# Exponentials and products of a second head moved one place forward in a hand-ordered attention pass

## The chip, the cores and the metric

One core of a Trainium2 chip runs the whole program. The metric is the device time of one execution in microseconds (us); the runs shown take the median of several executions. TensorE (PE in the profile, PEld for its weight loads), VectorE (DVE), ScalarE (ACT), GpSimd (POOL) and SyncE (SP, which here only issues transfers) run side by side, each in the order of its own program, and wait for one another on semaphores.

## What is computed

For four sequences of 512 tokens with 512 features, the reference takes

```
x = x + attn(cond(x, side, side, w, u, c), W_qkvz, W_ba, conv_w, ..., W_out)
x = x + ffn(cond2(x, side, side, w2, u2, c), weight, bias)
```

`cond` and `cond2` are two-sided scans with decay over time, gated by a sigmoid of x; `ffn` is one matrix product with binarized weights. Nearly all the time goes to `attn`, a gated delta rule over 32 value heads (16 pairs that share a query and a key head), worked in chunks of 64 tokens in the reference:

```
g = cumsum(g); decay = where(tril, exp(g[:, None] - g[None, :]), 0)
M = where(stril, (k * beta) @ k.T * decay, 0)
T = solve_triangular(eye + M, eye, lower=True)
v_c = T @ (v * beta);  k_cumdecay = T @ (k * beta * exp(g))
# then, chunk by chunk, with a state of 128 x 128 per head:
attn = (q @ k.T) * decay;  v_new = v_c - k_cumdecay @ state
out = (q * exp(g)) @ state + attn @ v_new
state = state * exp(g_last) + (k * exp(g_last - g)).T @ v_new
```

## The kernel before, in words

There are three phases: the first scan (`mix_phase`), attention (`attention_phase`) and the last product (`ffn_phase`). The change is in attention alone.

**Passes.** Attention has 64 iterations, 16 head pairs by 4 sequences, with chunks of 128 tokens, so 4 chunks and 2 heads (`h`) in each. They are pipelined over 66 passes: in one pass every engine works on iteration l (its projections of queries and keys, its decays and its matrix B), on m = l - 1 (its values, the inverse of its matrix) and on n = l - 2 (the walk over the chunks and the output). At the start and end some of the three are missing. `LOOP` calls an engine's `body` once per pass.

**The order inside a pass** is written out by hand. For ScalarE and VectorE it is a loop over slots k = 0 to 19. The walk over the chunks and the convolutions are in slots 0 to 8. In slots 9 to 19 eleven products (jobs 0 to 10, job = k - 9) build the inverse by doubling; each is made for head 0 and head 1, with four matmuls of 128x128 a head, into the PSUM banks `lane`. A product of a head waits until the one before it of the same head was taken out of `lane`: by VectorE for jobs 4, 6, 7, 9 and 10 (`finish_product`, an add into `pinv`, `slot` or `pair`), and by ScalarE for the others (a copy, line 998). Between the products TensorE has other work in its order: `out_half(j, h)`, one matmul with float32 operands, stands behind products 3 to 6 (one each), behind product 7 (two), and behind products 8 and 9 (one each).

**Decays and B.** `mask_gates` on GpSimd prepares the tile `gb`. ScalarE turns it into the decays in place: `exp_decay(l, h)`, four exps of 128x128 a head (line 944), for head 0 in slot 12 and for head 1 in slot 14, there with `exp_small` (lines 968, 969) behind it. At the top of a slot the copy of that slot's product comes first. In slot 14 that is product 5's. `b_matrix(l, h)` on VectorE multiplies key products, a column and the decays into `pair` (line 1171, four operations a head; head 0 has one more ahead of them), for head 0 in slot 13 and for head 1 in slot 15. Slot 15 has `finish_product` of product 6 ahead of it, and `add_out(n, 0)` (line 1216) behind it; slot 16 begins with `finish_product` of product 7.

**Who waits for B.** GpSimd's `off_blocks` makes `lower` (line 1295) of each head as soon as its part of B is there. SyncE's `gather_blocks` waits for both heads and sends the diagonal blocks off; GpSimd inverts them, and they come back for the next pass's product 0. In every fourth pass ScalarE has `mix_inverse` (lines 958 to 961, two table loads) in slot 15; the next thing it does for the products is the copy of product 8 in slot 17.

Of the kernel before, what the change touches and what calls it, by code (L numbers as in the profile page):

```python
# [17 lines left out]
CH = 128  # L18
# [457 lines left out]
def attention_phase(nc, ctx, t):  # L476

    with ExitStack() as c:
# [419 lines left out]
        @block.scalar  # L898
        def _(act):
            a = nc.scalar.activation  # L900
            W = lambda name, v: act.wait_ge(S[name], v)

            def tap0(kind, it, i):
                act.drain()
                if i == 0:
                    W(kind + "_cols_ready", it + 1)
                W(kind + "_full", 2 * it + i + 1)
                weights = cwqk if kind == "qk" else cwv
                a(cacc[:, i, :], PROJ_BANK[kind][i][:, :], ACT.Copy, scale=weights[:, i, 3:4]).then_inc(S[kind + "_tap0_ready"], 1)  # L909

            def silu(kind, it, i, dst):
                W(kind + "_conv_done", 2 * it + i + 1)
                a(dst, cacc[:, i, :], ACT.Silu).then_inc(S[kind + "_ready"], 1)

            def silu_z(m, i, q):
                W("z_full", 2 * m + i + 1)
                a(gate_z[q][:, i, :], PROJ_BANK["z"][i][:, :], ACT.Silu).then_inc(S["z_ready"], 1)

            def scale_u(n, ch, p):
                W("u_full", 4 * n + ch + 1)  # L920
                for h in range(HPG):
                    ins = a(uvec[:, h, :], rb[:, sl(h, HD)], ACT.Copy, scale=sm2[p]["cpos"][:, ch, h:h + 1])  # L922
                ins.then_inc(S["u_ready"], 1)

            def squares_out(n, ch):
                act.drain()
                W("o_ready", 4 * n + ch + 1)
                for h in range(HPG):
                    if h:
                        act.drain()  # L930
                    ins = a(junk[:, :], oraw[:, ch, h, :], ACT.Square, accum_out=sm["oss"][:, ch, h:h + 1])  # L931
                ins.then_inc(S["ss_ready"], 1)

            def query_squares(l):
                W("qtok_full", l + 1)
                a(sq[:, 0, :], x1[:, :], ACT.Square).then_inc(S["squares_ready"], 1)

            def exp_decay(l, h):
                W("gneg_ready", l + 1)
                if l > 0:  # L940
                    W("attn_ready", 2 * l)
                W("masked", 2 * l + h + 1)
                for ch in range(NCH):
                    ins = a(decay[:, h, ch, :], gb[:, h, sl(ch, CH)], ACT.Exp, bias=sm["gneg"][:, ch, h:h + 1])
                ins.then_inc(S["decay_ready"], 1)

            def mix_exps(u, k, b):
                W("mix_clipped", u + 1)
                a(mix_e[:, :, :], mix_e[:, :, :], ACT.Exp).then_inc(S["mix_exp_ready"], 1)

            def mix_scale(u, k, b):
                W("mix_back_ready", u + 1)
                a(mix_e[:, 0, :], mix_e[:, 0, :], ACT.Copy, scale=t["omd"][:, 1, k, b:b + 1])
                a(mix_q[:, :], mix_q[:, :], ACT.Copy, scale=t["omd"][:, 1, k, b:b + 1]).then_inc(S["mix_scaled_ready"], 1)

            def mix_inverse(u, k, b):
                W("mix_den_ready", u + 1)
                a(mix_e[:, 0, :], mix_e[:, 0, :], ACT.Ln)
                a(mix_q[:, :], mix_q[:, :], ACT.Copy, scale=t["scale"][:, b:b + 1])
                act.drain()  # L960
                a(mix_e[:, 0, :], mix_e[:, 0, :], ACT.Exp, scale=-1.0).then_inc(S["mix_inverse_ready"], 1)

            def load_input(b):
                nc.scalar.dma_start(xs[b % 2][:, :, :, :].bitcast(F32), t["mix_dram"][b]).then_inc(S[f"xs{b % 2}_in"], 16)

            def exp_small(l, p):
                W("sk_ready", l + 1)
                a(sm2[p]["edec"][:, :, :], sm["edd"][:, :, :], ACT.Exp)
                a(sm2[p]["egl"][:, :, :], glast[:, :, :], ACT.Exp).then_inc(S["exps_ready"], 1)

            def copy_ktok(m, q):
                W("ktok_full", m + 1)
                for ch in range(NCH):
                    for h in range(HPG):
                        ins = a(ktok[:, ch, h, :], rc[:, sl(ch, HD)], ACT.Copy, scale=sm2[q]["edec"][:, ch, h:h + 1])
                ins.then_inc(S["ktok_ready"], 1)

            def copy_vtok(m):
                W("irk_ready", m + 1)
                for half, bank in ((0, ra), (1, rb)):  # L980
                    W("vtok_full", 2 * m + half + 1)
                    for j in range(2):
                        ch = 2 * half + j
                        ins = a(vtok[:, ch, :, :].rearrange("p h e -> p (h e)"), bank[:, sl(j, 256)], ACT.Copy, scale=irk[:, ch:ch + 1])
                    ins.then_inc(S["vtok_ready"], 1)

            def body(l, m, n, b):
                L, A, B, p = l is not None, m is not None, n is not None, b % 2
                q = 1 - p
                if B:  # L990
                    scale_u(n, 0, p)
                for k in range(SLOTS):
                    job = k - FIRST
                    if A and job >= 0 and job not in ADDED:

                        for h in range(HPG):
                            act.wait_ge(prod_full[h], JOBS * m + job + 1)
                            a(DEST[job][:, h, :, :].rearrange("p c s -> p (c s)"), lane[h][:, :], ACT.Copy).then_inc(copied[h], 1)  # L998
                    if B and k in (1, 3, 5):
                        scale_u(n, (k + 1) // 2, p)  # L1000
                    if B and k in (1, 3, 5, 7):
                        squares_out(n, (k - 1) // 2)
                    if A:
                        if k == 0:
                            tap0("v", m, 0)
                        elif k == 1:
                            tap0("v", m, 1)
                        elif k == 3:
                            silu("v", m, 0, vT[:, 0, :])
                        elif k == 5:  # L1010
                            silu("v", m, 1, vT[:, 1, :])
                    if L:
                        if k == 4:
                            tap0("qk", l, 0)
                        elif k == 6:
                            tap0("qk", l, 1)
                        elif k == 7:
                            if B:
                                W("kq_full", 3 * n + 3)
                            silu("qk", l, 0, qkT2[p][:, 1, :])  # L1020
                        elif k == 8:
                            silu("qk", l, 1, qkT2[p][:, 0, :])
                        elif k == 10:
                            query_squares(l)
                        elif k == 12:
                            exp_decay(l, 0)
                        elif k == 14:
                            exp_decay(l, 1)
                            exp_small(l, p)
                    if A:  # L1030
                        if k == 8:
                            copy_ktok(m, q)
                            silu_z(m, 0, q)
                        elif k == 9:
                            copy_vtok(m)
                        elif k == 11:
                            silu_z(m, 1, q)
                            if L and 0 < l < ITERS - 1:
                                load_input((b + 1) % BATCH)
                    if L and k == 15:  # L1040
                        if b == 0:
                            mix_exps(*mix_unit(l))
                        elif b == 1:
                            mix_scale(*mix_unit(l))
                        elif b == 3:
                            mix_inverse(*mix_unit(l))

            s0, s1, s2 = slot
            DEST = [s0, s1, s2, lower, pinv, s0, pinv, pinv, s1, s2, None]
            LOOP(act, body)  # L1050


        @block.vector
        def _(dve):
# [163 lines left out]
            def body(l, m, n, b):  # L1218
# [8 lines left out]
                for k in range(SLOTS):  # L1227
# [27 lines left out]
                    if L:  # L1255
# [18 lines left out]
                            small(l, p)  # L1274
                        elif k == 13:
                            b_matrix(l, 0, p)
                        elif k == 15:
                            b_matrix(l, 1, p)
                    if B and k in (15, 16, 17):
                        add_out(n, {15: 0, 16: 1, 17: 2}[k])  # L1280
# [307 lines left out]
```

## Time and profile before

| | |
|---|---|
| Median of 3 runs | 3442.65 us (3435.81 to 3442.66) |
| The profiled execution | 3442.66 us, of which the span from first to last instruction is 3440.2 us |
| Busy share of PE / PEld / DVE / ACT / POOL | 93% / 74% / 73% / 58% / 46% |
| Mean granted clock of TensorE | 0.985 |

The busy share is that of time in which at least one instruction of an engine is in flight. A matmul's end is modelled, and matmuls overlap, so the starts say more than the lengths. In the views below, a row merges neighbouring instructions of a line; "x8" is their count, and the bracket at the end gives the idle time of the engine just before, with what ended it ("issue" is none that the profile shows).

### The profile page before, as it was taken

How to read it: one execution, taken by the hardware profiler on the slowest of the kernel's cores; microseconds unless marked ns; L12 is line 12 of the kernel's file. 1: busy time of each engine (PE TensorE's matmuls, PEld its weight loads, DVE VectorE, ACT ScalarE, POOL GpSimd, SP SyncE). 2: the span in 40 equal slices, each digit the busy share in tenths (PEclk: the TensorE clock that was granted, in tenths of full speed). 3: DMA queues.
4: the chain of work that ended last, by engine and by line, in shares of the span. 5: the costliest groups of instructions: out<-in, count | busy, mean ns of one | idle time of the engine just before them, and what ended most of it. 6: DMA issues, size and time to landing. Idle time of an engine off the chain costs nothing. (4 is left out here: it accounts for less than half of the span.)

```text
span 3440.2 us, 57288 instructions
## 1 busy us (share of the span) xinstructions
PE 3198.9 (93%) x18210; PEld 2536.0 (74%) x18210; DVE 2510.4 (73%) x5351; ACT 1980.4 (58%) x4826; POOL 1584.7 (46%) x2825
## 2 busy tenths in 40 slices
PE   0249999999999999999999999999999999999977
PEld 0238787787877878778877878778787788878753
DVE  7756777777777777777777777777777777777743
ACT  6725665566555665556655666555655566555631
POOL 7643545444454445444454545444454535454310
PEclk9989999999999999999999999999999999999978
DMA  3322222222222322222222222222222222232102
GB/s 112 127 60 74 83 82 59 83 84 74 70 78 82 87 78 61 83 85 71 82 65 83 87 77 75 72 82 75 77 65 83 86 77 88 59 83 80 41 7 110
DMA packets 295389, 265.67 MB, mean 77 GB/s; under 512 B 221584, under 2 KB 250384, under 8 KB 285840
## 3 DMA queue, kind: packets, MB, share of 16 engines
q1 hardware_dynamic: 286160, 131.99, 15.6%
q10 hardware_dynamic: 8928, 130.03, 10.2%
q8 instruction: 145, 2.38, 0.3%
q14 instruction: 156, 1.28, 0.1%
HBM read 232.30 MB, written 29.62 MB: 76 GB/s over the span
## 5 line engine op out<-in xcount | busy, mean ns | idle before, releaser
L689 PE MATMUL x<-xs,w_high 128*128 128x512 f32 x3072 | 1054.3, 424 | 24.0 <-POOL w_low L1336 13.5
L922 ACT ACTIVATE uvec<-rb,cpos 128x128 f32<-128x128 f32 x512 | 160.0, 364 | 856.6 <-PE rb L709 856.6
L689 PE MATMUL x<-xs,w_low 128*128 128x512 f32 x1536 | 609.0, 396 | 0.0
L689 PEld LDWEIGHTS x<-xs,w_high 128*128 128x128 f32 x3072 | 525.8, 191 | 87.8 <-POOL w_low L1336 14.0
L998 ACT ACTIVATE slot<-lane 128x512 fp32r<-128x512 f32 x640 | 364.5, 649 | 147.7 <-PE lane L813 147.7
L1319 POOL TENSOR_TENSOR block_step<-block_in 64x14 f32<-64x14 f32 (+6 forms) x896 | 229.6, 256 | 341.6 <-DMA block_in<-blocks_dram 220.3
L689 PEld LDWEIGHTS x<-xs,w_low 128*128 128x128 f32 x1536 | 289.8, 189 | 66.4
L1295 POOL TENSOR_TENSOR lower<-bt,offdiag 128x512 fp32r<-128x512 f32 x128 | 163.3, 1276 | 366.1 <-DVE bt L1171 361.5
L1078 DVE SCALAR_TENSOR_TENSOR cacc<-x,cwv,cacc 128x511 f32<-128x511 f32 (+2 forms) x384 | 281.7, 747 | 38.3 <-ACT cacc L909 3.5
L1078 DVE SCALAR_TENSOR_TENSOR cacc<-x,cwqk,cacc 128x511 f32<-128x511 f32 (+2 forms) x384 | 281.2, 746 | 27.1 <-ACT cacc L909 5.9
L1321 POOL TENSOR_TENSOR block_in<-block_in,block_step 64x14 f32<-64x14 f32 (+6 forms) x896 | 237.3, 265 | 131.1 <-issue 5.9
L1376 POOL TENSOR_TENSOR rstd<-rarg,powers 128x8 f32<-128x8 f32 x64 | 106.0, 1656 | 409.7 <-DVE rarg L1115 409.7
L778 PE MATMUL x<-vT,w_out 128*128 128x512 f32 x512 | 278.4, 627 | 0.9 <-DVE vT L1159 0.9
L813 PE MATMUL lane<-pinv,slot 128*128 128x128 f32 x1536 | 270.8, 319 | 1.2 <-ACT slot L998 0.9
L813 PEld LDWEIGHTS lane<-pinv,slot 128*128 128x128 f32 x1536 | 203.0, 193 | 92.2 <-issue 59.2
L1104 DVE SCALAR_TENSOR_TENSOR wvec<-ra,egn,vtok 128x128 f32<-128x128 f32 x384 | 117.0, 346 | 174.0 <-PE ra L698 174.0
L1388 POOL TENSOR_TENSOR irk<-skt,powers 128x4 f32<-128x4 f32 x64 | 64.5, 1008 | 355.1 <-PE x L689 338.7
L1187 DVE TENSOR_TENSOR pinv<-lane,pinv 128x512 fp32r<-128x512 f32 x256 | 164.6, 684 | 27.2 <-PE lane L813 27.2
L931 ACT ACTIVATE junk<-oraw 128x128 f32<-128x128 f32 x512 | 159.1, 311 | 40.7 <-issue 2.1
L1153 DVE TENSOR_TENSOR oraw<-oraw,rstd 128x1024 f32<-128x1024 f32 x64 | 129.0, 2015 | 61.2 <-POOL rstd L1376 61.2
L1309 POOL TENSOR_TENSOR gb<-gb,causal 128x512 f32<-128x512 f32 x128 | 164.5, 1285 | 18.5
L1189 DVE TENSOR_TENSOR slot<-lane,slot 128x512 fp32r<-128x512 f32 x128 | 88.6, 692 | 108.6 <-PE lane L813 108.6
(230 smaller groups left out, 7458.4 us busy)
## 6 DMA issues: line engine op xcount, KB each, us to landing
xs<-mix_dram ACTq DMA_DIRECT2D x62, 2048.0 KB, 7.7
gb<-cum_dram SPq DMA_DIRECT2D x128, 256.0 KB, 4.2
w_in<-in_w_qkvz SPq DMA_DIRECT2D x48, 512.0 KB, 4.1
w_out<-in_w_out SPq DMA_DIRECT2D x16, 512.0 KB, 5.8
blocks_dram<-bt SPq DMA_DIRECT2D x512, 8.0 KB, 1.5
inverse_dram<-block_out SPq DMA_DIRECT2D x64, 128.0 KB, 2.2
inv<-inverse_dram SPq DMA_DIRECT2D x512, 16.0 KB, 1.9
xacc<-in_x SPq DMA_DIRECT2D x4, 1024.0 KB, 10.8
```

The source lines that it names most:

```text
L689: ins = mm(PROJ_BANK[kind][i][:, :], w, x, start=(k == 0 and j == 0), stop=(k == KC - 1 and j == 2))
L778: ins = mm(OUT_BANK[j][:, :], w_out[:, h, sl(j, P)], hT[:, h, :], start=(h == 0), stop=(h == HPG - 1))
L813: ins = mm(lane[h][:, sl(ch, CH)], a, b, start=True, stop=True)
L922: ins = a(uvec[:, h, :], rb[:, sl(h, HD)], ACT.Copy, scale=sm2[p]["cpos"][:, ch, h:h + 1])
L931: ins = a(junk[:, :], oraw[:, ch, h, :], ACT.Square, accum_out=sm["oss"][:, ch, h:h + 1])
L998: a(DEST[job][:, h, :, :].rearrange("p c s -> p (c s)"), lane[h][:, :], ACT.Copy).then_inc(copied[h], 1)
L1078: ins = v.scalar_tensor_tensor(out=cacc[:, i, j:SEQ], in0=PROJ_BANK[kind][i][:, 0:SEQ - j], scalar=weights[:, i, 3 - j:4 - j], in1=cacc[:, ...
L1187: ins = v.tensor_tensor(pinv[:, h, :, :], made, pinv[:, h, :, :], ALU.add)
L1295: ins = g.tensor_tensor(lower[:, h, :, :], pair[p][:, h, :, :], t["offdiag"][:, :].unsqueeze(1).to_broadcast([P, NCH, CH]), ALU.mult)
L1309: g.tensor_tensor(x, x, t["causal"][:, :].unsqueeze(1).to_broadcast([P, NCH, CH]), ALU.add).then_inc(S["masked"], 1)
L1319: g.tensor_tensor(step, block_in[:, 0:i, i:i + 1].to_broadcast(shape), block_in[:, i:i + 1, i + 1:BLK].to_broadcast(shape), ALU.mult)
L1321: g.tensor_tensor(block_in[:, 0:i, i + 1:BLK], block_in[:, 0:i, i + 1:BLK], step, ALU.add)
```

## The change

Head 1's exps follow head 0's in slot 12, `exp_small` goes to slot 13 (which has no copy), and head 1's part of B goes from slot 15 to slot 14 (which has no add). The first hunk is in ScalarE's helper, the second in its slot list, the third in VectorE's slot list.

```diff
-            def exp_decay(l, h):
+            def exp_decay(l):
                 W("gneg_ready", l + 1)
                 if l > 0:
                     W("attn_ready", 2 * l)
-                W("masked", 2 * l + h + 1)
-                for ch in range(NCH):
-                    ins = a(decay[:, h, ch, :], gb[:, h, sl(ch, CH)], ACT.Exp, bias=sm["gneg"][:, ch, h:h + 1])
-                ins.then_inc(S["decay_ready"], 1)
+                for h in range(HPG):
+                    W("masked", 2 * l + h + 1)
+                    for ch in range(NCH):
+                        ins = a(decay[:, h, ch, :], gb[:, h, sl(ch, CH)], ACT.Exp, bias=sm["gneg"][:, ch, h:h + 1])
+                    ins.then_inc(S["decay_ready"], 1)
...
                         elif k == 12:
-                            exp_decay(l, 0)
-                        elif k == 14:
-                            exp_decay(l, 1)
+                            exp_decay(l)
+                        elif k == 13:
                             exp_small(l, p)
...
                         elif k == 13:
                             b_matrix(l, 0, p)
-                        elif k == 15:
+                        elif k == 14:
                             b_matrix(l, 1, p)
```

## Rows read from the trace of the kernel before

**Rows 1.** The page's busy shares, and the granted clock in 40 slices.

```profile
PE 3198.9 (93%) x18210; PEld 2536.0 (74%) x18210; DVE 2510.4 (73%) x5351; ACT 1980.4 (58%) x4826; POOL 1584.7 (46%) x2825
...
PEclk9989999999999999999999999999999999999978
```

**Rows 2.** Waits of the weight loads: us in total, times, longest.

```profile
PEld lane L813 <- DVE pinv L1187: 47.2, 126, 0.7
PEld lane L813 <- ACT slot L998: 41.4, 127, 1.1
```

**Rows 3.** Timeline of weight loads in one pass, products 6 to 8: start, us.

```profile
1670.00 0.86 PEld L813 LDWEIGHTS lane<-pinv,slot 128*128 128x128 f32 x7 [0.24 <-issue]
...
1671.76 0.86 PEld L813 LDWEIGHTS lane<-pinv,slot 128*128 128x128 f32 x7 [0.23 <-issue]
...
1673.08 0.19 PEld L778 LDWEIGHTS ra<-vT,w_out 128*128 128x128 f32 x1 [0.24 <-issue]
1673.51 0.19 PEld L778 LDWEIGHTS ra<-vT,w_out 128*128 128x128 f32 x1 [0.24 <-issue]
1674.18 1.12 PEld L813 LDWEIGHTS lane<-identr,pinv 128*128 128x128 f32 x8 [0.49 <-DVE pinv L1187]
```

**Rows 4.** Timeline of matmuls, product 0 of two neighbouring passes.

```profile
1655.80 1.09 PE L813 MATMUL lane<-inv,lower 128*128 128x128 f32 x8
...
1703.87 1.09 PE L813 MATMUL lane<-inv,lower 128*128 128x128 f32 x8
```

**Rows 5.** Timeline of ScalarE, slots 12 to 14 of that pass.

```profile
1666.41 1.28 ACT L944 ACT_TABLE_LOAD   x1
1667.71 1.28 ACT L944 ACTIVATE gb<-gb,gneg 128x128 f32<-128x128 f32 x4
1668.89 1.05 ACT L998 ACTIVATE slot<-lane 128x512 fp32r<-128x512 f32 x2
1669.85 1.27 ACT L944 ACTIVATE gb<-gb,gneg 128x128 f32<-128x128 f32 x4
```

**Rows 6.** Timeline of the first pass with products: copy, then next product's load.

```profile
263.85 1.09 ACT L998 ACTIVATE slot<-lane 128x512 fp32r<-128x512 f32 x2 [1.52 <-PE lane L813]
...
264.50 0.41 PEld L813 LDWEIGHTS lane<-slot 128*128 128x128 f32 x3
```

**Rows 7.** Timeline of the first pass of all (l = 0), which has no products.

```profile
220.94 2.44 ACT L944 ACTIVATE gb<-gb,gneg 128x128 f32<-128x128 f32 x8
...
222.46 3.20 DVE L1171 SCALAR_TENSOR_TENSOR bt<-cacc,cneg,gb 128x128 f32<-128x128 f32 x8
...
223.49 1.04 ACT L949 ACTIVATE mix_e<-mix_e 128x1024 f32<-128x1024 f32 x1
223.68 1.30 POOL L1295 TENSOR_TENSOR lower<-bt,offdiag 128x512 fp32r<-128x512 f32 x1 [1.81 <-DVE bt L1171]
225.58 0.68 DVE L1177 TENSOR_TENSOR attn<-rc,gb 128x512 f32<-128x512 f32 x1
```

**Rows 8.** Timeline of VectorE and GpSimd in the pass of rows 3.

```profile
1669.05 1.14 DVE L1171 SCALAR_TENSOR_TENSOR bt<-cacc,cneg,gb 128x128 f32<-128x128 f32 x4
1670.27 1.27 POOL L1295 TENSOR_TENSOR lower<-bt,offdiag 128x512 fp32r<-128x512 f32 x1 [4.31 <-DVE bt L1171]
1670.60 1.29 DVE L1187 TENSOR_TENSOR pinv<-lane,pinv 128x512 fp32r<-128x512 f32 x2 [0.40 <-PE lane L813]
...
1671.80 1.13 DVE L1171 SCALAR_TENSOR_TENSOR bt<-cacc,cneg,gb 128x128 f32<-128x128 f32 x4
1672.85 0.68 DVE L1216 TENSOR_TENSOR xacc<-xacc,x 128x512 f32<-128x512 f32 x1
...
1673.45 1.28 DVE L1187 TENSOR_TENSOR pinv<-lane,pinv 128x512 fp32r<-128x512 f32 x2
```

**Rows 9.** Weight loads in a pass with `mix_inverse`: `out_half`, then product 9.

```profile
1338.25 0.30 PEld L778 LDWEIGHTS rb<-vT,w_out 128*128 128x128 f32 x2
1339.41 0.74 PEld L813 LDWEIGHTS lane<-slot,bt 128*128 128x128 f32 x6 [0.85 <-ACT slot L998]
```

## The prediction

> **What bounds the kernel now.** I began with the page's busy shares: TensorE's matmuls stand at 93% [rows 1]. That could be modelled ends, so I read the waits of its weight loads: over the whole kernel the products wait 126 times for VectorE's `pinv` add and 127 times for ScalarE's `slot` copy, but only 47.2 and 41.4 us in all, much of it queue spacing (the "0.24" that stands before loads that wait for nothing) [rows 2]. The question is how near this chain is to costing time.
>
> The weight loads of one pass answer it [rows 3]. A product has eight loads; the first goes ahead while the matmuls before it still run, and from the second on they come as the array gets free, 0.11 apart (seven in 0.86). The second load of product 6 stands at 1670.00, of product 7 at 1671.76. The 1.75 us between are eight matmuls at 0.11 (0.89) and one `out_half` of two passes at 0.43 (0.86; the pass pitch is 1673.08 to 1673.51). So the array has no hole there, in a pass of 1703.87 - 1655.80 = 48.07 us [rows 4]. TensorE's in-order stream sets the time in this stretch, and the copies and adds are hidden, as long as they are not later than now by more than a small slack.
>
> That slack for product 6: it needs the copy of product 5, head 0, which starts on ScalarE at 1668.89 [rows 5]. In the first pass with products, where no `out_half` covers, copy to first load takes 263.85 to 264.50, that is 0.65 [rows 6], and the second load would be 0.11 later. Counted back from 1670.00, the copy may start at 1670.00 - 0.11 - 0.65 = 1669.24. The slack is 0.35 us.
>
> What stands before that copy on ScalarE? A table load, then four exps of head 0 from 1667.71, and the copy right behind them with no idle [rows 5]. So the engine runs flat out into this copy, and whatever is put in front of it moves it one for one.
>
> **The change, part by part.** Two instruction groups move on ScalarE, one on VectorE; none is added or removed, and no DMA's issuer changes. It acts in the 63 passes that have both a current iteration l and an older m (66 passes, less the first and the last two).
>
> *Head 1's exps and `exp_small` go ahead of the copy of product 5.* The first pass (l = 0, no products) already runs this order in the kernel before: eight exps from 220.94, the two small ones, and the next operation at 223.49, 2.55 later [rows 7]. So the copy will start at 1667.71 + 2.55 = 1670.26 instead of 1668.89, 1.37 late. Less the slack of 0.35, product 6's second load goes from 1670.00 to 1671.02: **+1.02 us**. Where they stood (from 1669.85 on [rows 5]) they cost nothing: ScalarE then waited for products. Nothing covers them in the new place, since TensorE's next instruction is product 6 itself.
>
> *`b_matrix` of head 1 goes ahead of the add of product 6.* The add now starts 0.60 after product 6's second load (1670.00 to 1670.60 [rows 3, 8]), so it would be ready at 1671.62. `b_matrix(1)` can start when head 1's exps end, about 1667.71 + 2.44 = 1670.15 [rows 5, 7], and takes 1.13 [rows 8]: alone it would end before and be free. But GpSimd starts its `lower` for head 0 at 1670.27, right behind `b_matrix(0)` [rows 8], and the two would now overlap. The first pass shows this overlap: eight of `b_matrix`'s operations take 3.20 there against 1.14 + 1.13 in a steady pass, and VectorE's next operation starts 225.58 - 223.68 = 1.90 after GpSimd's `lower` [rows 7]. I take that, as it is the same order of the same operations: the add of product 6 starts at 1670.27 + 1.90 = 1672.17, 0.55 later than it would be ready. The bounds for this term are nothing, if the overlap costs nothing, and 0.26 more, one more of the four operations (1.14 over four, less overlap), if GpSimd gets in first.
>
> Add to first load takes 0.73 (1673.45 to 1674.18 [rows 3, 8]). So product 7's second load comes at 1672.17 + 0.73 + 0.11 = 1673.01, against 1671.76: **+1.25 in all so far**, where an unhindered product 7 would be at 1671.02 + 1.75 = 1672.77. Head 1's add follows 0.60 behind head 0's, but its loads are due only 0.45 behind (four at 0.11): **another 0.15**. At product 8 the shift is 1.40.
>
> *What is won back.* Now `b_matrix(1)` and `add_out(0)` hold product 7's add until 1673.45 [rows 8], and product 8 shows a wait of 0.49 [rows 3]. That looks like the gain of the change, but most is cover: the last out pass starts 0.43 after 1673.51, at 1673.94, and runs to 1674.37, so head 0 loses nothing. Head 1's add ends at 1673.45 + 1.28 = 1674.73, and its load at about 1674.78 is due at 1674.37 + 0.33 = 1674.70. **-0.08 us** per pass goes. After the change that add starts after 1672.17 + 1.20 + 0.60 = 1673.97 while product 8 is due at 1673.01 + 0.15 + 2.61 = 1675.77, so this wait is gone.
> In every fourth pass (16) ScalarE's `mix_inverse` holds the copy of product 8: TensorE waits 0.85 for it, and from the `out_half` load to product 9's is 1339.41 - 1338.25 = 1.16, where two passes at 0.43 are 0.86 [rows 9]. `mix_inverse` starts behind the same ScalarE work as now, and TensorE comes 1.4 later, so these 0.30 vanish: 16 x 0.30 = **-5 us** in all.
>
> *Nothing else moves the end.* SyncE's gather and GpSimd's `lower` of head 1 wait for `b_matrix(1)` and come earlier, relative to the stream; their result is for the next pass, and the view of rows 2 lists no wait of a product for a DMA. The next exps wait on TensorE's chain and shift along with it. What follows product 10 is again TensorE in order, so no hole takes up a shift.
>
> Sum: 63 x (1.40 - 0.08) = 83, less 5: +78 us. The profiled execution took 3442.66 us (span 3440.2), the median of the runs is 3442.65, so both bases are the same: **3442.7 + 78 = 3521 us**, +2.3%.
>
> **The rivals.**
> *No collision between VectorE and GpSimd* (17%): `b_matrix(1)` then lies wholly in VectorE's wait, and only ScalarE's lateness is left: 63 x (1.02 - 0.08) - 5 = 54, so 3497 us. For it: 0.55 hangs on which operation starts when, by hundredths. Against it: the first pass, with the same order, paid it.
> *GpSimd starts first* (10%): head 1's first operation is ready at about 1670.15 plus a semaphore's delay, GpSimd starts at 1670.27; in the first pass VectorE was ahead. If it is behind, 0.26 more per pass: 3521 + 16 = 3537 us. The page "SBUF — State Buffer" of the Trainium skill (section "SBUF: two separate sides") has this as a lock: whichever of a VectorE operation with two SBUF inputs and a GpSimd operation starts first has the shared ports for its whole length, and the other blocks. By that rule the sum is 3521 us if VectorE is first and 3537 us if GpSimd is; the trace agrees as far as one `b_matrix` group in the first pass shows.
> *Faster* (5%): if the copy of product 5 were not held up. Then only the gains count: 63 x 0.08 + 5 = 10, so 3433 us. It decides from a copy start of 1669.24 on, so the eight exps would have to begin by 1669.24 - 2.55 = 1666.69, before the 1.28 us table load that starts at 1666.41 is over [rows 5]. Only a table load that went away could give that, and there is just the one, for the first exps, which need it in either order; the second group of exps has none before it now.
> *No change* (4%): a later wait of TensorE takes up the shift. The waits listed for products are for ScalarE and VectorE work that itself follows TensorE [rows 2], so I see none that could.
> *A lower clock* (4%): the holes in TensorE's work grow from about 0.1 to 1.5 us in 48. The granted clock is full in the middle slices [rows 1] and low only at the start and end, where the engine has far longer holes. One pass in ten at half clock would add more than 100 us.
> The forecast itself gets 55%, and 5% go to a shift outside these cases on the slow side.
>
> **How the numbers follow.** Predicted 3521 us. The range 3491 to 3544 takes in the rivals at 3497 and 3537 with a few us at each side; with the forecast's own spread (3511 to 3531) that holds 82%. Within 0.2% (7 us) counts as no change: faster 5%, same 4%, slower 91%.
>
> **What would show it.** On ScalarE eight exps and the two small ones in a row, then the copy of product 5 about 2.55 after the first exp; before product 6's first load a wait for `slot` of about 1 us. One `b_matrix` operation of head 1 of about 1.3 us beside GpSimd's `lower`. Product 6 to 7 at 2.0 instead of 1.75. Product 8 without a wait for `pinv`, and no wait of product 9 for `mix_inverse`. A pass of about 49.4 us instead of 48.1. It would be wrong if product 6's wait stays under 0.4, or if the pass gets longer by much more than 1.3: then a queue I hold to be free is not.

## The result, and the profile after

| | before | after |
|---|---|---|
| Median, us (5 runs each) | 3442.65 (3435.81 to 3446.3) | 3521.08 (3519.41 to 3523.88) |
| The profiled execution, us | 3442.66 | 3524.28 |
| Its span, us | 3440.2 | 3522.4 |

The ratio is 1.023, with a 95% interval of 1.0216 to 1.0245: the change makes the kernel 2.3% slower. The medians differ by 78.4 us, the profiled executions by 81.6, the spans by 82.2.

The page's busy shares and granted clock of the kernel after, for [rows 1]:

```profile
PE 3234.7 (92%) x18210; PEld 2530.5 (72%) x18210; DVE 2579.0 (73%) x5351; ACT 1979.9 (56%) x4826; POOL 1592.4 (45%) x2825
...
PEclk9989999999999999999999999999999999999978
```

The numbers of instructions and the clock are the same. From this view one would learn nearly nothing: TensorE goes from 93% to 92%. The one thing in it is that VectorE does the same 5351 instructions in 68.6 us more.

The waits of the weight loads in the kernel after (total us, times, longest), for [rows 2]:

```profile
PEld lane L813 <- ACT slot L999: 113.4, 127, 2.0
...
PEld rb L709 <- DVE wvec L1104: 89.1, 192, 1.4
...
PEld ra L697 <- DVE state L1091: 58.3, 128, 1.2
PEld lane L813 <- DVE pinv L1187: 56.0, 64, 1.2
```

The products' waits for ScalarE's copy grew by 72.0 us, those for VectorE's add by 8.8 while their count fell from 126 to 64: the small wait of product 8 has gone, and one of 0.89 stands at product 7. The sum, 80.8, is near the whole loss, though these waits hold queue spacing too; the steps below divide it exactly. (ScalarE's lines stand one lower in the file than before, so `slot` is now copied by line 999.)

The weight loads of one steady pass of the kernel after, products 5, 6, 7 and 8, for [rows 3]:

```profile
1704.62 0.86 PEld L813 LDWEIGHTS lane<-slot,lower 128*128 128x128 f32 x7 [0.23 <-issue]
...
1707.25 1.00 PEld L813 LDWEIGHTS lane<-pinv,slot 128*128 128x128 f32 x8 [1.55 <-ACT slot L999]
...
1709.37 1.12 PEld L813 LDWEIGHTS lane<-pinv,slot 128*128 128x128 f32 x8 [0.89 <-DVE pinv L1187]
...
1711.81 0.19 PEld L813 LDWEIGHTS lane<-identr,pinv 128*128 128x128 f32 x1 [0.24 <-issue]
1712.24 0.86 PEld L813 LDWEIGHTS lane<-identr,pinv 128*128 128x128 f32 x7 [0.24 <-issue]
```

Read by the second load of each product, as the prediction did: a group of x8 holds the first load too, so its second load is 0.11 behind its start. That gives 1704.62, 1707.36, 1709.48 and 1712.24, or steps of 2.74, 2.12 and 2.76 where the kernel before has 1.75, 1.75 and 2.61.

ScalarE, VectorE and GpSimd in the same pass, for [rows 5] and [rows 8]:

```profile
1702.78 1.28 ACT L945 ACT_TABLE_LOAD   x1
1704.08 2.45 ACT L945 ACTIVATE gb<-gb,gneg 128x128 f32<-128x128 f32 x8
1705.42 3.29 DVE L1171 SCALAR_TENSOR_TENSOR bt<-cacc,cneg,gb 128x128 f32<-128x128 f32 x8
1706.43 0.19 ACT L969 ACTIVATE edec<-edd 128x8 f32<-128x8 f32 x1
1706.53 0.19 ACT L970 ACTIVATE egl<-glast 128x8 f32<-128x8 f32 x1
1706.63 1.05 ACT L999 ACTIVATE slot<-lane 128x512 fp32r<-128x512 f32 x2
1706.64 1.40 POOL L1295 TENSOR_TENSOR lower<-bt,offdiag 128x512 fp32r<-128x512 f32 x1 [4.31 <-DVE bt L1171]
1708.64 1.27 DVE L1187 TENSOR_TENSOR pinv<-lane,pinv 128x512 fp32r<-128x512 f32 x2
1708.79 1.28 POOL L1295 TENSOR_TENSOR lower<-bt,offdiag 128x512 fp32r<-128x512 f32 x1 [0.75 <-DVE bt L1171]
```

Eight exps and the two small ones stand in a row, and the copy starts 1706.63 - 1704.08 = 2.55 after the first. VectorE's eight operations of `b_matrix` take 3.29 us instead of 1.14 + 1.13, and the add of product 6 starts right behind them without any idle.

One line's instructions in that pass, VectorE's `b_matrix` (shortest, median and longest, ns):

```profile
L1171 DVE SCALAR_TENSOR_TENSOR bt<-cacc,cneg,gb x8: 339/344/1367, 1705.4 to 1708.4; 128x128 f32<-128x128 f32 x8
```

One of the eight takes four times the median: it is head 1's second, which starts at 1706.83, while GpSimd's `lower` runs. The same view of the kernel before, for its first pass (where the two overlap) and for the pass of [rows 8] (where they do not):

```profile
L1171 DVE SCALAR_TENSOR_TENSOR bt<-cacc,cneg,gb x8: 339/347/1355, 222.5 to 225.3; 128x128 f32<-128x128 f32 x8
...
L1171 DVE SCALAR_TENSOR_TENSOR bt<-cacc,cneg,gb x8: 340/345/352, 1669.1 to 1672.6; 128x128 f32<-128x128 f32 x8
```

Product 0 of two neighbouring passes of the kernel after, for [rows 4]:

```profile
1692.19 1.09 PE L813 MATMUL lane<-inv,lower 128*128 128x128 f32 x8
...
1741.65 1.09 PE L813 MATMUL lane<-inv,lower 128*128 128x128 f32 x8
```

A pass is 49.46 us, where it was 48.07. Over all passes the mean went from 48.15 to 49.49, 1.34 us more, and 63 times that is 84.

### The profile page after: what moved, and what is told of

It reads as the page before. It is cut to its first block and busy times, and to the rows that moved or that the text cites. A ratio compares the mean times of both kernels' runs of the same rounds, so it can differ in the third digit from the quotient of the medians.

```text
span 3522.4 us, 57224 instructions
## 1 busy us (share of the span) xinstructions
PE 3234.7 (92%) x18210; PEld 2530.5 (72%) x18210; DVE 2579.0 (73%) x5351; ACT 1979.9 (56%) x4826; POOL 1592.4 (45%) x2825
## 3 DMA queue, kind: packets, MB, share of 16 engines
q14 instruction: 155, 1.27, 0.1%
## 5 line engine op out<-in xcount | busy, mean ns | idle before, releaser
L1295 POOL TENSOR_TENSOR lower<-bt,offdiag 128x512 fp32r<-128x512 f32 x128 | 171.0, 1336 | 321.5 <-DVE bt L1171 321.5
L813 PE MATMUL lane<-pinv,slot 128*128 128x128 f32 x1536 | 246.3, 299 | 50.9 <-ACT slot L999 46.6
L1171 DVE SCALAR_TENSOR_TENSOR bt<-cacc,cneg,gb 128x128 f32<-128x128 f32 x512 | 210.5, 472 | 5.6 <-ACT gb L945 0.9
```

The costliest lines, as they stand in the source:

```text
L813: ins = mm(lane[h][:, sl(ch, CH)], a, b, start=True, stop=True)
L1171: ins = v.scalar_tensor_tensor(out=pair[p][:, h, ch, :], in0=kks[:, ch, :], scalar=sm["cneg"][:, ch, h:h + 1], in1=decay[:, h, ch, :], op0 ...
L1295: ins = g.tensor_tensor(lower[:, h, :, :], pair[p][:, h, :, :], t["offdiag"][:, :].unsqueeze(1).to_broadcast([P, NCH, CH]), ALU.mult)
```

## The experiments

Each ran on one chip with runs of the kernel before in the same job; "+58" means against their median (3438.0 us for the first four, 3434.25 for the next four, 3437.22 for the last two). Where an expectation gives a time on the scale of 3442.7, compare its distance from that with the distance measured here.

**ScalarE's half alone.** The kernel after, with `b_matrix(1)` back in slot 15:

```diff
-                        elif k == 14:
+                        elif k == 15:
                             b_matrix(l, 1, p)
```

> The changed kernel with b_matrix of head 1 back in slot 15: ScalarE's half of the change alone. Theory (late copy plus collision): product 6 is shifted by 1.02 us per pass, product 7 follows at 1.75 again, product 8 keeps its old 0.08 of waiting, the mix_inverse passes get their 0.30 back: 3442.7 + 63 x 1.02 - 5 = 3502 us. Rival A (the late copy is the whole cost, the order on VectorE costs nothing): 3521 us as for the whole change. Rival B (only VectorE's order costs, ScalarE's copy is hidden): 3443 us.

Measured: 3496.35 us (3494.14 to 3496.45), ratio 1.0167 (1.0151 to 1.0182), +58. Weight loads of products 5 to 8:

```profile
1694.89 0.86 PEld L813 LDWEIGHTS lane<-slot,lower 128*128 128x128 f32 x7 [0.23 <-issue]
...
1697.53 1.00 PEld L813 LDWEIGHTS lane<-pinv,slot 128*128 128x128 f32 x8 [1.55 <-ACT slot L999]
...
1699.42 0.86 PEld L813 LDWEIGHTS lane<-pinv,slot 128*128 128x128 f32 x7 [0.24 <-issue]
...
1701.81 1.12 PEld L813 LDWEIGHTS lane<-identr,pinv 128*128 128x128 f32 x8 [0.45 <-DVE pinv L1187]
```

The wait of 1.55 for the copy is there as in the kernel after, the wait at product 7 is gone (step 1.79), and the small wait of product 8 is back, now 0.45. The expectation was +59. So ScalarE's order alone costs about three quarters of the loss.

**VectorE's half alone.** The kernel before, with `b_matrix(1)` in slot 14, while head 1's exps stay behind the copy:

```diff
-                        elif k == 15:
+                        elif k == 14:
                             b_matrix(l, 1, p)
```

> The kernel before with b_matrix of head 1 in slot 14: VectorE's half alone, while head 1's exps stay behind the copy of product 5. Theory: the add of product 6 now waits behind b_matrix(1), which waits for exps that end 1671.12 in the pass shown; its first operation also meets GpSimd's lower until 1671.54; the add starts about 1672.40 instead of 1670.60, product 7's second load at 1673.24 instead of 1671.76, +1.48, and 0.15 for head 1, less 0.08 and the mix_inverse passes: +1.47 x 63 = 93, 3536 us. Rival (VectorE's half is harmless by itself and only ScalarE's costs): 3443 us.

Measured: 3531.67 us (3528.06 to 3537.16), ratio 1.0272 (1.0254 to 1.029), +94. VectorE in one pass:

```profile
1710.48 1.14 DVE L1171 SCALAR_TENSOR_TENSOR bt<-cacc,cneg,gb 128x128 f32<-128x128 f32 x4
1712.58 1.33 DVE L1171 SCALAR_TENSOR_TENSOR bt<-cacc,cneg,gb 128x128 f32<-128x128 f32 x4 [0.96 <-ACT gb L944]
1713.84 1.27 DVE L1187 TENSOR_TENSOR pinv<-lane,pinv 128x512 fp32r<-128x512 f32 x2
```

and its weight loads of products 6 and 7:

```profile
1711.43 0.86 PEld L813 LDWEIGHTS lane<-pinv,slot 128*128 128x128 f32 x7 [0.24 <-issue]
...
1714.56 1.12 PEld L813 LDWEIGHTS lane<-pinv,slot 128*128 128x128 f32 x8 [2.05 <-DVE pinv L1187]
```

VectorE stands idle 0.96 for exps of head 1 that come late, with product 6's add queued behind. Half of the change costs more than all of it. The halves, +58 and +94, do not add to +78: with the exps early VectorE no longer waits for data, and since product 6 is late by 1.0 then, the add may be that much later before it costs more.

**No collision.** The kernel after, with GpSimd's `lower` of head 0 waiting until B of both heads is there, so that it does not run beside `b_matrix(1)`:

```diff
-                    pool.wait_ge(S["b_ready"], 2 * l + h + 1)
+                    pool.wait_ge(S["b_ready"], 2 * l + 2)
```

> The changed kernel, but GpSimd's lower of head 0 waits until both heads' parts of B are written, so it no longer runs beside b_matrix of head 1. Theory: the four operations of head 1 take 1.13 us again and lie in VectorE's wait; left is ScalarE's lateness less what was won back, 63 x (1.02 - 0.08) - 5 = 54, 3497 us. Rival A (the collision costs nothing on the way that sets the end): 3521 us, unchanged. Rival C (GpSimd's later start costs in its turn, as its block inversion ends later): above 3521 us.

Measured: 3492.01 us (3489.79 to 3497.86), ratio 1.0158 (1.0141 to 1.0176), +54. VectorE and GpSimd in one pass:

```profile
1692.83 2.27 DVE L1171 SCALAR_TENSOR_TENSOR bt<-cacc,cneg,gb 128x128 f32<-128x128 f32 x8
1695.18 2.51 POOL L1295 TENSOR_TENSOR lower<-bt,offdiag 128x512 fp32r<-128x512 f32 x2 [5.44 <-DVE bt L1171]
1695.36 1.29 DVE L1187 TENSOR_TENSOR pinv<-lane,pinv 128x512 fp32r<-128x512 f32 x2 [0.26 <-PE lane L813]
```

The eight operations take 2.27 instead of 3.29, and the add now waits for TensorE instead of the other way round. Steps of the products are 2.74, 1.79 and 2.61. The collision is worth the difference to the kernel after: by the ratios 0.0072 of 3440 us, 25 us, in a part of the kernel where no instruction was added.

**ScalarE's two small ones behind the copy.** The kernel after, with `exp_small` in slot 14, so the copy starts 0.2 us sooner:

```diff
-                        elif k == 13:
+                        elif k == 14:
                             exp_small(l, p)
```

> The changed kernel with exp_small back behind the copy of product 5, so that copy starts 0.20 us earlier. Theory: product 6 starts 0.20 earlier but its add is held by VectorE's b_matrix(1) and its collision until the same moment, so product 7 and the time stay as in the change: 3521 us, within 3 us. Rival (the costs simply add, every 0.1 us of ScalarE ahead of the copy counts): 63 x 0.20 = 13 less, 3508 us.

Measured: 3518.8 us (3517.81 to 3523.61), ratio 1.0236 (1.0219 to 1.0253), no gain over the kernel after. Weight loads of products 5 to 7:

```profile
1708.27 0.86 PEld L813 LDWEIGHTS lane<-slot,lower 128*128 128x128 f32 x7 [0.23 <-issue]
...
1710.70 1.00 PEld L813 LDWEIGHTS lane<-pinv,slot 128*128 128x128 f32 x8 [1.35 <-ACT slot L999]
...
1713.02 1.12 PEld L813 LDWEIGHTS lane<-pinv,slot 128*128 128x128 f32 x8 [1.09 <-DVE pinv L1187]
```

The expectation's rival, 13 us less, lies outside the interval. The wait moved by 0.20 from product 6 to product 7: 1.35 + 1.09 = 2.44 here, 1.55 + 0.89 = 2.44 after. Two late things on one chain give the later of the two, not their sum, and at product 7 the collision is the later one.

**The slack of 0.35, measured.** The kernel before, with one, then two, of head 1's exps ahead of the copy:

```diff
+            EARLY = 1          # second kernel: 2
...
-                for ch in range(NCH):
+                for ch in range(h * EARLY, NCH):
...
+                if h == 0:
+                    W("masked", 2 * l + 2)
+                    for ch in range(EARLY):
+                        a(decay[:, 1, ch, :], gb[:, 1, sl(ch, CH)], ACT.Exp, bias=sm["gneg"][:, ch, 1:2])
```

> The kernel before, with one of head 1's four exps (0.29 us) moved ahead of the copy of product 5. Theory: 0.29 lies within the slack of 0.35, so product 6 stays where it is and the time is that of before, within 3 us. Rival (no slack, each 0.29 counts): 63 x 0.29 = 18 us more.

> The kernel before, with two of head 1's four exps (0.585 us) moved ahead of the copy of product 5. Theory: 0.585 - 0.35 = 0.235 beyond the slack, 63 x 0.235 = 15 us, less up to 4 us that the mix_inverse passes get back: 11 us more than before. Rival (no slack): 37 us more; rival (slack of a whole copy or more): no change.

Measured: with one, 3434.23 us, ratio 1.000 (0.9991 to 1.0009), nothing. With two, 3447.92 us (3441.96 to 3456.19), ratio 1.0044 (1.0031 to 1.0057), +14. Weight loads of products 5 and 6 with two exps early:

```profile
1671.22 0.86 PEld L813 LDWEIGHTS lane<-slot,lower 128*128 128x128 f32 x7 [0.23 <-issue]
...
1673.08 1.00 PEld L813 LDWEIGHTS lane<-pinv,slot 128*128 128x128 f32 x8 [0.77 <-ACT slot L1004]
```

The step is 1673.19 - 1671.22 = 1.97, 0.22 more than 1.75, in 63 passes 14 us. Products 8 and 9 get a part of that back, so the mean pass of this trace is 48.31 us where the kernel before has 48.15, 10 us in all. That is close to the 11 expected; the medians' 14 has an interval of 11 to 20. The first 0.29 us of lateness was free, and of the second 0.22 came through, which puts the slack at 0.585 - 0.22 = 0.36. The slack that the prediction counted back from three rows is real.

**What the small waits are worth.** The kernel before, with `add_out(0)` moved from between the adds of products 6 and 7 to behind the latter, and `mix_inverse` parted so that its last exp no longer holds product 8's copy:

```diff
-                    if B and k in (15, 16, 17):
-                        add_out(n, {15: 0, 16: 1, 17: 2}[k])
+                    if B and k == 16:
+                        add_out(n, 0)
+                        add_out(n, 1)
+                    elif B and k == 17:
+                        add_out(n, 2)
...
+                    if L and k == 17 and b == 3:
+                        mix_inverse_exp(*mix_unit(l))
```

> The kernel before with the two small holes of its products removed without moving the exps: add_out(0) behind the add of product 7 instead of ahead of it, and the second half of mix_inverse behind the copy of product 8. Theory: product 8 no longer waits for head 1's add (63 x 0.08 = 5 us) and product 9 no longer for ScalarE in 16 passes (16 x 0.30 = 5 us): 10 us less than before, 0.3%. Rival (GpSimd's inversion, which then waits for the later mix_inverse, becomes late for the next pass): no gain or a loss.

Measured: 3424.09 us (3423.46 to 3425.94), ratio 0.9971 (0.996 to 0.9982), -10. Product 8's loads follow as in a full stream:

```profile
1667.59 0.86 PEld L813 LDWEIGHTS lane<-pinv,slot 128*128 128x128 f32 x7 [0.23 <-issue]
...
1669.77 0.19 PEld L813 LDWEIGHTS lane<-identr,pinv 128*128 128x128 f32 x1 [0.24 <-issue]
1670.20 0.86 PEld L813 LDWEIGHTS lane<-identr,pinv 128*128 128x128 f32 x7 [0.24 <-issue]
```

This is all that stands behind the 0.49 that the kernel before shows at product 8 and the 0.85 at product 9: 63 x 0.08 + 16 x 0.30 = 10 us, as the prediction had it, and no more.

**Where the real holes are.** The waits after show two larger ones, 89.1 us for `wvec` and 58.3 us for `state`; the kernel before has 89.3 and 58.7. Both are in the walk over the chunks, where each step goes round TensorE, VectorE and ScalarE, and TensorE fills its waits with projections. A projection is twelve matmuls. Three of the six in a pass are issued as 3, 3 and 6 around a step; this kernel issues them as 4, 4 and 4. The other three, issued as 6 and 6, become 8 and 4 by the same edit (one of them stands ahead of the walk's first step, the others behind the walk):

```diff
-            def proj_quarter(kind, i, k, m, n, l, p):
+            def proj_third(kind, i, c, m, n, l, p):
...
+                for q in range(4 * c, 4 * c + 4):
+                    k, j = q // 3, q % 3
...
-                proj("v", 0, 2, 3)
+                proj("v", 0, 2)
...
```

> The kernel before with each projection issued as 4 + 4 + 4 matmuls around the walk over the chunks instead of 3 + 3 + 6. The weight loads of lines 697 and 709 waited 58.7 + 21.1 + 89.3 us, about 0.22 each beyond the queue spacing. Theory: TensorE fills those two waits with one matmul more (0.23) each and takes them from a place with about 0.5 to spare, up to 1.2 us a pass, 75 us less; but VectorE's own order (three conv taps between the walk's steps) stands at about 5.5 us a step too, so probably only the first step gains, 28 us less than before. Rival (the waits are the distance of the engines' chain, not of TensorE's filling): no change.

Measured: 3383.33 us (3382.85 to 3387.61), ratio 0.9854 (0.9841 to 0.9868), -51. The waits of its weight loads:

```profile
PEld ra L698 <- DVE state L1092: 49.0, 128, 1.2
...
PEld rb L710 <- DVE wvec L1105: 44.9, 192, 1.1
...
PEld rc L721 <- ACT uvec L923: 31.5, 129, 0.9
```

The wait for `wvec` is halved. What the three as 8 and 4 do to the time was not measured apart; the two halves of the last one stand behind products 0 and 2, where the step after product 0 grew by 0.46 us and the one after product 2 shrank by as much. I had called -28 the likely size; the sign was right, the size too small. VectorE in one step shows what is left:

```profile
1714.83 0.61 DVE L1105 SCALAR_TENSOR_TENSOR wvec<-ra,egn,vtok 128x128 f32<-128x128 f32 x2 [0.89 <-PE ra L699]
...
1716.28 2.23 DVE L1079 SCALAR_TENSOR_TENSOR cacc<-x,cwv,cacc 128x509 f32<-128x509 f32 x3
1718.42 0.34 DVE L1092 SCALAR_TENSOR_TENSOR state<-state,egl,rc 128x128 f32<-128x128 f32 x1
```

VectorE is idle 0.89 before `wvec`, then runs three convolution taps straight into `state`, which is due.

**A tap moved into that idle time.** As the last kernel, with the third tap between `outputs` and `deltas` in slots 2 and 4 instead of behind both (slot 6, which the diff also writes anew, has no `deltas` and keeps its order):

```diff
+                    if B and k in (0, 2, 4, 6):
+                        outputs(n, k // 2, p)
+                    if A and k in (2, 4):
+                        conv_tap("v", m, k // 2 - 1, 3)
+                    if L and k == 6:
+                        conv_tap("qk", l, 0, 3)
...
+                        if k in (0, 2, 4):
+                            deltas(n, k // 2 + 1, p)
```

> The projection in thirds, and the third conv tap of each half moved on VectorE into its wait between the state's update and the delta of the next chunk. Theory: VectorE's order was the limit of the second and third step of the walk; its wait of about 0.9 us takes the tap of 0.67, so these steps shorten as well, by up to 0.3 each: 20 to 40 us less than the thirds alone, about 3355 on the scale where before is 3434. Rival (TensorE, not VectorE, is now the limit): the same as the thirds alone, 3383 us; rival (the tap runs into the delta's time and lengthens the chain): more than 3383 us.

Measured: 3358.39 us (3351.07 to 3360.01), ratio 0.9759 (0.9744 to 0.9774), -79. Between the two ratios lie 0.0095 of 3437 us, 33 us, between the spans (3381.1 and 3358.2) 23, and by the mean pass (47.35 and 46.86) 30. VectorE in a step:

```profile
1699.37 0.42 DVE L1099 TENSOR_TENSOR oraw<-rc,oq 128x256 f32<-128x256 f32 x1
1699.88 0.75 DVE L1079 SCALAR_TENSOR_TENSOR cacc<-x,cwv,cacc 128x509 f32<-128x509 f32 x1
1700.67 0.61 DVE L1105 SCALAR_TENSOR_TENSOR wvec<-ra,egn,vtok 128x128 f32<-128x128 f32 x2
...
1703.96 0.61 DVE L1092 SCALAR_TENSOR_TENSOR state<-state,egl,rc 128x128 f32<-128x128 f32 x2 [0.31 <-PE rc L723]
```

The tap lies where the idle time was, and `state` now waits for TensorE, not for VectorE.

**All that helped, together.** The last kernel with the edits of the one before the projections (adds and `mix_inverse`), and nothing of the change:

> The version of e9 with the two small holes of the products removed as in e7. Theory: they are in another stretch of the pass, so the 10 us add up: 10 less than e9. Rival (the wait for the later mix_inverse or the later add of head 1 now falls on a shorter pass, so something becomes late): less than 10, or nothing.

Measured: 3350.3 us (3348.62 to 3352.76), ratio 0.9744 (0.9731 to 0.9758), span 3349.2, -87. It is 2.6% faster than the kernel before. The expectation was 10 us less than the last kernel; the medians give 8, though the two intervals overlap, and the mean pass is 0.14 us shorter, 9 us in all.

## Why the prediction was right, and which term was off

The time (3521.08 measured, 3521 predicted) is closer than the working deserves. The terms, by the median steps between products over all passes (for `mix_inverse`, by what is left of the mean):

| Term, us per pass | predicted | measured |
|---|---|---|
| Product 6 waits for the copy | 1.02 | 0.99 |
| Product 7 waits for the add behind `b_matrix(1)` | 0.23 | 0.37 |
| Head 1's add | 0.15 | 0.15 |
| Product 8's wait goes | -0.08 | -0.08 |
| `mix_inverse` (16 passes at 0.30) | -0.08 | -0.08 |

**The copy.** Right to a few hundredths: 2.55 from first exp to copy, and a slack of 0.35 that the kernels with one and two exps early bracket. That ScalarE ran without idle into the copy was the row that decided the sign.

**The collision, the term that was mis-sized.** The step was right, and the rival at 3497 did not come about: the kernel without the collision measured +54, which is what that rival said, and the kernel after +78. But the prediction took 1.90 from the start of `lower` to VectorE's next operation [rows 7]; here it is 1708.64 - 1706.64 = 2.00. The 0.10 shows in GpSimd's own operation: it takes 1.40 here, 1.30 in the first pass and 1.28 when it meets nothing (the second `lower` of the same pass). It started at 1706.64, while VectorE's first operation of head 1 ran (1706.56 to 1706.91), took about 0.12 longer than alone, and then VectorE's second took 1.37 instead of 0.34. In the first pass it started 0.16 behind that first operation, in the steady passes 0.08 (median). Counted from VectorE's first operation of head 1 instead of from `lower`, the two passes agree: 2.07 us to VectorE's next work there, 2.08 here (median). So the stretch was right and the point it was counted from was not. The rest of the 0.14 is that product 6's second load comes 0.72 behind the start of `lower`, where the prediction had 0.75. The page "SBUF — State Buffer" of the Trainium skill (section "Who interferes with whom") has both: a VectorE instruction with two SBUF inputs against a GpSimd instruction that reads SBUF, the later one waiting for the whole of the earlier one, and no such wait with one SBUF input. The trace agrees: the adds (one input in PSUM) run in 1.27 for two beside the second `lower`, which takes 1.28. The rival "GpSimd starts first" at 3537 did not come about as told: VectorE was first in every pass, by 0.08 in the median, and still only one of its operations got through ahead.

**What is won back.** Both small terms are as forecast: product 8 waits for nothing, and in a pass with `mix_inverse` the loads of product 9 follow the `out_half` without a hole. The kernel after, for [rows 9]:

```profile
1366.64 0.30 PEld L778 LDWEIGHTS rb<-vT,w_out 128*128 128x128 f32 x2
1367.18 0.19 PEld L813 LDWEIGHTS lane<-slot,bt 128*128 128x128 f32 x1 [0.24 <-ACT slot L999]
1367.61 1.75 PEld L813 LDWEIGHTS lane<-slot,bt 128*128 128x128 f32 x15 [0.24 <-issue]
```

The experiment that removed the same two holds from the kernel before, and gained 10 us, shows their worth from the other side.

**The sum.** With the measured terms it would be 63 x 1.35 = 85 us, not 78. The mean pass gives 84, the spans 82.2, the medians 78.4. The median of the kernel before also differed between jobs by 8 us (3434.25 to 3442.65), so which of these is the truest was not settled; the mis-sized term of 6 to 9 us is hidden in that spread. That the forecast met the median to the microsecond is therefore luck; that it was within 10 us is not.

**The clock** stayed as it was in all 40 slices, and no other wait took up the shift, so the rivals "lower clock" and "no change" are out. "Faster" would have needed a copy that is not held up.

## What to carry to other kernels

On a chain that passes through in-order engines, ask of each handover how late it may come, counted back from the second weight load of the next product, and of each engine whether it has idle time just ahead; work put in front of the handover was free here within that slack (0.29 of 0.35 us) and cost nearly one for one beyond it (0.22 of 0.235). A wait that the profile shows may be cover: 0.49 us shown were worth 0.08. Two late things on one chain cost the later of them; so an edit should be judged with its partner, as half of this one cost more than the whole.

## What the hardware showed

One GpSimd operation gets in between two VectorE operations that follow each other without idle: it came during the first, and the second waited (1.37 us instead of 0.34). It did so in all 64 passes with a `b_matrix`, and once, in the first pass, in the kernel before (1.36). So starting first did not keep VectorE's group of four together here. Over the kernel VectorE's line of B took 146.3 us before, 210.5 after and 145.5 without the collision, 1.02 us per pass, of which only about 0.4 came out as time.
